# Pairwise field products with a three-layer tower: first layer in two halves, packed layer parts, VectorE's additions placed by the groups of sums

**Profiler page.** One profiled execution on the slowest core, in us unless ns is written; L12 is line 12 of the kernel. 1 busy time (PEld: TensorE's weight loads), 2 busy tenths in 40 slices (PEclk: granted clock), 3 DMA queues, 4 the chain that ended last, 5 costly groups with the idle time before them and its releaser, 6 DMA issues.

```text
span 1282.6 us, 20245 instructions
## 1 busy us (share of the span) xinstructions
PE 1200.2 (94%) x5952; PEld 418.2 (33%) x5952; DVE 1004.8 (78%) x880; ACT 741.8 (58%) x5301; POOL 604.8 (47%) x646
## 2 busy tenths in 40 slices
PE   0568999999999999999999999999999999999999
PEld 0222333333343333333343333333334333333333
DVE  0299998888827899998935989899971989999970
ACT  0102986755411887988522488798821288797741
POOL 7777777777726777425125777705322720000000
PEclk9889999999999999999999999999999999999999
DMA  6122333232302323222201322312211221111000
GB/s 200 27 68 60 77 77 76 69 77 72 79 25 56 77 77 76 66 59 51 74 25 41 77 77 76 77 52 76 66 41 25 57 59 51 50 58 50 18 1 0
DMA packets 42437, 77.56 MB, mean 60 GB/s; under 512 B 14916, under 2 KB 14916, under 8 KB 42184
## 3 DMA queue, kind: packets, MB, share of 16 engines
q1 hardware_dynamic: 21840, 55.26, 14.3%
q0 software_dynamic: 20480, 21.01, 8.4%
q10 hardware_dynamic: 8, 0.01, 0.0%
HBM read 76.22 MB, written 0.01 MB: 59 GB/s over the span
## 4 chain that ended last, share of the span: by engine, by line
PE 83%; DVE 7%; issue 5%; POOL 4%; DMA 0%; ACT 0%; DVEq 0%
PE t_ps L525 33%; PE z_ps L551 18%; PE t_ps L539 16%; PE t_ps L575 6%; DVE product L448 3%; PE x_ps L502 3%; POOL near_rows L310 2%; PE t_ps L587 2%; DVE far_product L463 2%; POOL rows L314 2%; DVE zb L472 2%; PE t_ps L518 1%; PE t_ps L578 1%; PE t_ps L526 1%; PE t_ps L595 1%
## 5 line engine op out<-in xcount | busy, mean ns | idle before, releaser
L448 DVE TENSOR_TENSOR product<-t_ps,q 128x1024 f32<-128x1024 f32 x504 | 600.8, 1217 | 142.4 <-PE t_ps L526 141.1
L353 ACT ACTIVATE far_product<-far_product 128x64 f32<-128x64 f32 x2544 | 608.8, 242 | 139.7 <-DVE far_product L463 139.5
L314 POOL DMA_INDIRECT rows<-tbl,ids_sb x512 | 483.2, 944 | 389.8 <-PE x_ps L502 239.0
L525 PE MATMUL t_ps<-q,w 64*128 64x512 f32 x1008 | 521.3, 620 | 19.7 <-DVE product L448 12.3
L526 PE MATMUL t_ps<-q,w 64*128 64x512 f32 x1008 | 523.0, 622 | 0.0
L353 ACT ACTIVATION_READ_ACCUMULATOR far_product<-far_product 128x1 f32 x2544 | 478.4, 188 | 0.0
L463 DVE TENSOR_TENSOR far_product<-t_ps,near_rows 128x1024 f32<-128x1024 f32 x256 | 310.9, 1215 | 86.8 <-PE t_ps L540 86.8
L539 PE MATMUL t_ps<-wf,q 64*128 64x512 f32 x512 | 273.4, 616 | 10.7 <-DVE product L448 5.8
L540 PE MATMUL t_ps<-wf,q 64*128 64x512 f32 x512 | 274.1, 617 | 0.0
L525 PEld LDWEIGHTS t_ps<-q,w 64*128 64x128 f32 x1008 | 167.0, 187 | 315.5 <-issue 168.7
L551 PE MATMUL z_ps<-product,ones 128*32 128x512 f32 x2096 | 259.0, 599 | 0.0
(11 more groups left out here) (39 smaller groups left out, 326.8 us busy)
## 6 DMA issues: line engine op xcount, KB each, us to landing
w<-w_steps SPq DMA_DIRECT2D x68, 512.0 KB
wf<-w_far SPq DMA_DIRECT2D x64, 256.0 KB, 2.7
rows<-tbl,ids_sb POOLq DMA_INDIRECT x512, 2.4
near_rows<-tbl,ids_sb POOLq DMA_INDIRECT x128, 2.5
w_sb<-w SPq DMA_DIRECT2D x1, 1792.0 KB, 9.8
w_sb<-w SPq DMA_DIRECT2D x1, 512.0 KB, 10.3
ids_sb<-ids SPq DMA_DIRECT2D x1, 240.0 KB, 8.8
z_last<-dense_t SPq DMA_DIRECT2D x1, 128.0 KB, 9.3
```

The lines of the kernel that those rows point to most:

```text
L314: nc.gpsimd.indirect_dma_start(rows[:, s, t, h * E:(h + 1) * E], None, tables[f], bass.IndirectOffsetOnAxis(idx, axis=0)).then_inc(rows_in ...
L353: last = nc.scalar.activation(products[:, j, :], products[:, j, :], ACT.Copy, accum_out=sums[:, j:j + 1])
L448: nc.vector.tensor_tensor(product[:, count % R_SLOTS, :, :], t_ps[:, SLOT_OF[c, n] % T_SLOTS, :, :], by, ALU.mult)\
L525: nc.tensor.matmul(out[:, 0, :], ws[0:64, :], x[0:64], start=True, stop=True)
```

**Old kernel.**

- time, median of 3 runs: 1283.68 us (1283.35 to 1284.17)
- the profiled execution: its time, its span: 1284.77 us, 1282.6 us
- TensorE (PE) busy, matmuls: 1200.2 us, 94%
- VectorE (DVE) busy: 1004.8 us, 78%
- ScalarE (ACT) busy: 741.8 us, 58%
- GpSimd (POOL) busy: 604.8 us, 47%
- chain that ended last, by engine: PE 83%, DVE 7%, issue 5%, POOL 4%
- mean granted TensorE clock: 0.995 of full speed

**Computes.**

```python
e = jnp.stack([tbl_f[ids[:, f]] for f in range(40)], axis=1)         # 2048 x 40 x 64
p, q = e[:, rowidx], e[:, colidx]                                    # the 780 pairs i < j
z = jnp.einsum('bie,fie,bif->bi', p, param, q)                       # 2048 x 780
h = jnp.concatenate([z, dense_ctx], axis=1)                          # 2048 x 796
h = jnp.maximum(h @ W_top1 + b_top1, 0.0)                            # 512
h = jnp.maximum(h @ W_top2 + b_top2, 0.0)                            # 256
y = h @ W_top3                                                       # 2048 x 1
```

**Modification.** The first layer runs in two halves of two pieces, at steps 7 and 12; the second layer moves to step 17, the third to 21. The last block of rows of the first layer (12 near sums and 16 dense rows) is copied by transfers to four groups of 32 partitions, one for each piece, and each piece multiplies its own group. The third layer is computed in four column groups of 32, each for 128 batch columns. VectorE's additions of far products are placed by a table, VECTOR_AT: for early far steps two steps after them, otherwise at the step at which every second group of sums stands.

```diff
+VECTOR_AT = {}
+for _c in range(CHUNKS):
+    for _b, (_k, _t) in enumerate(FAR):
+        if _k <= 8 if _c == 0 else _b < 9:
+            VECTOR_AT[_c, _b] = FAR_AT[_c][_b] + 2
+    for _first, _end in GROUPS[1::2]:
+        _n = due(_c, _end - 1)
+        _made = [_b for _b in range(NB) if FAR_AT[_c][_b] <= _n - 2 and (_c, _b) not in VECTOR_AT]
+        if _made and FAR_AT[_c][_made[-1]] > _n - 6:
+            VECTOR_AT[_c, _made[-1]] = _n
 def by_vector(c, b):
-    k, t = FAR[b]
-    return (k <= 8 if c == 0 else b < 7) or t == 3
+    return (c, b) in VECTOR_AT
...
-TURN_AT, LAYER_AT = 4, (8, 12, 16)
+TURN_AT, LAYER_AT = 4, (7, 12, 17, 21)
...
-        z_last = sb("z_last", [P, CHUNKS, B])
+        z_pack = sb("z_pack", [P, CHUNKS, B])
-        w3_sb = sb("w3_sb", [P, H2 // P])
+        w3_sb = sb("w3_sb", [P, H2 // P, 32])
-        y_sb = h1[0:1, 0, :]
+        y_sb = h1[:, 0, 0:P]
+        z_last = h1[:, H1 // P - 1, :]
...
+            def pack(c):
+                sp.wait_ge(z_ready, (c + 1) * NZ)
+                for m in range(H1 // P):
+                    for grp in range(3):
+                        to = 32 * m + grp * LAST_ROWS // 3
+                        sp.dma_start(z_pack[to:to + LAST_ROWS // 3, c, :],
+                                     z_last[32 * grp:32 * grp + LAST_ROWS // 3, :]).then_inc(packed, 16)
             for c in range(CHUNKS):
                 for n, (kind, i) in enumerate(ORDER[c]):
+                    if c > 0 and n == 2:
+                        pack(c - 1)
...
             def store(c):
                 act.wait_ge(layer_ps, (c + 1) * PIECES)
-                nc.scalar.copy(y_sb, piece_bank(c, PIECES - 1)[0:1, :]).then_inc(layer_sb, 1)
+                nc.scalar.copy(y_sb, piece_bank(c, PIECES - 1)[:, 0:P]).then_inc(layer_sb, 1)
                 act.wait_ge(layer_sb, (c + 1) * PIECES)
-                act.dma_start(y[:, c * B:(c + 1) * B], y_sb).then_inc(y_out, 16)
+                act.dma_start(y[:, c * B:(c + 1) * B].rearrange("o (t b) -> (o t) b", b=P), y_sb[0:P:32, :])\
+                   .then_inc(y_out, 16)
...
             for c in range(CHUNKS):                  # VectorE
                 for n, (kind, i) in enumerate(ORDER[c]):
+                    for b in range(NB):
+                        if VECTOR_AT.get((c, b)) == n:
+                            add_far(c, b)
                     if kind == "near":
                         near_product(c, n, i)
                     else:
                         far_products(c, n, i)
-                    if n > 0 and ORDER[c][n - 1][0] == "far" and by_vector(c, ORDER[c][n - 1][1]):
-                        add_far(c, ORDER[c][n - 1][1])
...
-            def layer1(c):
+            def layer1(c, half):
+                pieces = range(2 * half, 2 * half + 2)
...
+                wait_slot(PIECE_SLOT[c, 2 * half])
+                for m in pieces:
                     for j in range(NZALL - 1):
                         nc.tensor.matmul(piece_bank(c, m), w1_sb[:, j, m * P:(m + 1) * P], z[:, j, :],
                                          start=(j == 0), stop=False)
-                    rows_used = 96 + DENSE
-                    nc.tensor.matmul(piece_bank(c, m), w1_sb[0:rows_used, NZALL - 1, m * P:(m + 1) * P],
-                                     z_last[0:rows_used, c, :], start=False, stop=True).then_inc(layer_ps, 1)
+                pe.wait_ge(packed, 16 * 3 * (H1 // P) * (c + 1))
+                for m in pieces:
+                    rows_used = slice(32 * m, 32 * m + LAST_ROWS + DENSE)
+                    nc.tensor.matmul(piece_bank(c, m), w1_sb[rows_used, NZALL - 1, m * P:(m + 1) * P],
+                                     z_pack[rows_used, c, :], start=False, stop=True).then_inc(layer_ps, 1)
...
             def layer3(c):
-                    last = nc.tensor.matmul(piece_bank(c, PIECES - 1)[0:1, :], w3_sb[:, j:j + 1], h2[:, j, :],
-                                            start=(j == 0), stop=(j == H2 // P - 1))
+                    for t in range(ROWT):
+                        last = nc.tensor.matmul(piece_bank(c, PIECES - 1)[32 * t:32 * t + 32, 0:P], w3_sb[:, j, :],
+                                                h2[:, j, t * P:(t + 1) * P], start=(j == 0), stop=(j == H2 // P - 1))
```

More of the change, by code:

```diff
@@ L53 @@
 FAR_AT = [{b: n for n, (kind, b) in enumerate(order) if kind == "far"} for order in ORDER]
-def by_vector(c, b):
-    k, t = FAR[b]
-    return (k <= 8 if c == 0 else b < 7) or t == 3
[L63 to L69, removed]
 GROUP, LAG, FAR_LAG = 4, 2, 2
@@ L74 @@
 LAST_Z = 2 * NR // ZT * ZT
+LAST_ROWS = 2 * (2 * NR - LAST_Z)
 NZF = NB // ROWT * 2 * NF // P
@@ L111, with by_vector @@
 GROUPS = [(first, min(first + GROUP, NR)) for first in range(0, NR, GROUP)]
+VECTOR_AT = {}
[8 more added lines that the diff above has]
+            VECTOR_AT[_c, _made[-1]] = _n
+def by_vector(c, b):
+    return (c, b) in VECTOR_AT
+VECTOR_ADDED, SCALAR_ADDED = {}, {}
+for _c in range(CHUNKS):
+    for _b in range(NB):
+        _last = (_c, _b - 1) if _b else (_c - 1, NB - 1)
+        _v = by_vector(_c, _b)
+        VECTOR_ADDED[_c, _b] = VECTOR_ADDED.get(_last, 0) + _v
+        SCALAR_ADDED[_c, _b] = SCALAR_ADDED.get(_last, 0) + (not _v)
 def q_place(c, k):
@@ L154, in _slots @@
                 take((c - 1, 0), PIECE_SLOT, ("layer", (c - 1) * PIECES + 2))
+            if c > 0 and (n == LAYER_AT[1] or c == CHUNKS):
                 take((c - 1, 2), PIECE_SLOT, ("layer", (c - 1) * PIECES + 4))
-            if c > 0 and (n == LAYER_AT[1] or c == CHUNKS):
+            if c > 0 and (n == LAYER_AT[2] or c == CHUNKS):
                 take((c - 1, 4), PIECE_SLOT, ("layer", (c - 1) * PIECES + 6))
-            if c > 0 and (n == LAYER_AT[2] or c == CHUNKS):
+            if c > 0 and (n == LAYER_AT[3] or c == CHUNKS):
                 take((c - 1, 6), PIECE_SLOT, ("layer", (c - 1) * PIECES + 7))
@@ L211, in build @@
         dense_in = sem("dense_in")
+        packed = sem("packed")
         y_out = sem("y_out")
@@ L267, in _ @@
             sp.dma_start(ids_sb[:, ROWT:, :], by_row[:, ROWT:, :]).then_inc(more_ids_in, 16)
-            sp.dma_start(z_last[96:96 + DENSE, :, :], dense_t.rearrange("d (c b) -> d c b", b=B))\
-              .then_inc(dense_in, 16)
+            for m in range(H1 // P):
+                sp.dma_start(z_pack[32 * m + LAST_ROWS:32 * m + LAST_ROWS + DENSE, :, :],
+                             dense_t.rearrange("d (c b) -> d c b", b=B)).then_inc(dense_in, 16)
             sp.dma_start(w1_sb[:], w1).then_inc(layers_in, 16)
@@ L286, in _ @@
                             load_far_weights(use)
+            pack(CHUNKS - 1)
         @block.gpsimd
@@ L361, in keep_z @@
                 else:
-                    nc.scalar.copy(z_last[0:96, c, :], z_ps[0:96, :]).then_inc(z_ready, 1)
+                    nc.scalar.copy(z_last[0:96, :], z_ps[0:96, :]).then_inc(z_ready, 1)
             def keep_far(c):
@@ L379, in store, with first_layer @@
                 act.wait_ge(layer_ps, (c + 1) * PIECES)
-                nc.scalar.copy(y_sb, piece_bank(c, PIECES - 1)[0:1, :]).then_inc(layer_sb, 1)
+                nc.scalar.copy(y_sb, piece_bank(c, PIECES - 1)[:, 0:P]).then_inc(layer_sb, 1)
                 act.wait_ge(layer_sb, (c + 1) * PIECES)
-                act.dma_start(y[:, c * B:(c + 1) * B], y_sb).then_inc(y_out, 16)
-            def first_layer(c):
-                if c > 0:
+                act.dma_start(y[:, c * B:(c + 1) * B].rearrange("o (t b) -> (o t) b", b=P), y_sb[0:P:32, :])\
+                   .then_inc(y_out, 16)
+            def first_layer(c, half):
+                if c > 0 and half == 0:
                     act.wait_ge(y_out, c * 16)
                 act.wait_ge(layers_in, 80)
-                for m in range(H1 // P):
+                for m in range(2 * half, 2 * half + 2):
                     relu1(c, m)
@@ L411, in _ @@
                     if c > 0 and n == LAYER_AT[0]:
-                        first_layer(c - 1)
+                        first_layer(c - 1, 0)
                     if c > 0 and n == LAYER_AT[1]:
+                        first_layer(c - 1, 1)
+                    if c > 0 and n == LAYER_AT[2]:
                         second_layer(c - 1)
-                    if c > 0 and n == LAYER_AT[2]:
+                    if c > 0 and n == LAYER_AT[3]:
                         store(c - 1)
@@ L425, in _ @@
             keep_far(CHUNKS - 1)
-            first_layer(CHUNKS - 1)
+            first_layer(CHUNKS - 1, 0)
+            first_layer(CHUNKS - 1, 1)
             second_layer(CHUNKS - 1)
@@ L564, in turn_far @@
                 last.then_inc(far_turned, 1)
-            def layer1(c):
[L567 to L573, removed]
+            def layer1(c, half):
+                pieces = range(2 * half, 2 * half + 2)
+                if half == 0:
+                    pe.wait_ge(layers_in, 80)
+                    pe.wait_ge(dense_in, 16 * (H1 // P))
+                    pe.wait_ge(z_ready, (c + 1) * NZ)
```

(29 more changed lines are left out.)

**Estimate beforehand.** VectorE was taken as nearly always busy, starved at TensorE's groups of sums, with TensorE the limit in the layers. Savings of 11 + 3 + 6 = 20 us from the kernel before gave 1264 us, range 1250 to 1276.

**After the run.** Faster: a run takes 1.6% less time than it did.

| | before | after |
|---|---|---|
| median | 1283.93 us (1283.35 to 1284.59) | 1263.45 us (1262.81 to 1263.85) |
| profiled execution, span | 1282.6 us | 1261.6 us |
| ratio | | 0.984, 95% interval 0.9823 to 0.9857 |

The account below looks back on a forecast made before the run.

Parts of the forecast that it names:

- the places of VectorE's additions: At the groups of sums: additions placed where a group starves VectorE, 6 us in all.
- the packing: First layer's last part and third layer, on the path in three chunks and the tail: 4 x 2.7 = 11 us.
- the halves: First layer in halves: VectorE consumes a further two-step backlog, mostly eaten by sums; 1 us per chunk, 3 in all.
- the discount: At the sums: five more additions covered at 0.9 us give 4 us per chunk, half counted in three chunks: 6 us.
- By chance about half already did: Of some 13 additions per chunk now put where sums starve VectorE, about half already stood there before the change.
- The packing of the first layer: First layer's last part: four matmuls of 0.86 us become two concurrent pairs, 1.7 us less per chunk.
- The packing of the third layer: Third layer, 1.88 us, in column groups of 32: about 0.8 us, 1.0 less, on the path in three chunks and tail.
- The other side: Later additions hold far buffers, two restarts per layer each cost 2.7 us, nothing gained at sums: 1291 us; slower 0.04.
- The packing transfers: In the first layer: they hide behind the ten us of the first half's other matmuls.

**Why the prediction was right in its time, and wrong in its terms.**

The time, 1264 us, was met by 1263.45, with the range 1250 to 1276. The sum was 6 us for the places of VectorE's additions, 11 for the packing and 3 for the halves; alone, these parts measured 1.05%, 0.49% and 0.01% of about 1284 us by their ratios, that is 13.5, 6.3 and 0 us (14.1, 6.8 and 0.1 by the medians). Two terms were too large and one too small by about as much: that the sum came out within a microsecond was luck.

**The main cause: VectorE's additions fall where TensorE's sums would leave VectorE without work.** The prediction named this, and it holds. With the new places alone the kernel took 1270.97 us beside 1285.02. With as many additions, as evenly spread, but three to six steps ahead of the next group of sums, the otherwise changed kernel took 1294.49 us, 30 us more than with the change. Steps 27 to 187 of the third chunk (a step is one multiplication of VectorE; the layers stand before step 27) hold the same work in each kernel, fifteen additions among it; in them VectorE waited 16.1 us for TensorE before, 12.7 after and 21.7 with the additions away from the sums. When a group of sums comes up, VectorE has at most two steps of work left (2 x 1.13 us from start to start), and TensorE needs 1.85 us of sums and then about a microsecond for the next step (0.62 and 0.42), longer with a transposition between. An addition of 1.13 us close ahead of that fills the hole; three to six steps ahead it has been worked off before the hole opens. Bringing 28 additions of the four chunks close to the sums made steps 27 to 187 13.8 us shorter, 0.5 us each; taking some 50 away from there made them 31.5 us longer, 0.6 us each. An addition three steps or more ahead can also delay the very product that the sums wait for; no run separates that from the hole left open.

**The step that failed there is the discount.** "By chance about half already did" was right: in the second chunk seven of fourteen later additions stood at the step of a group of sums or two ahead of it, where the change has all fourteen (the fifteenth, at step 27, is the same in every kernel). The prediction then gave the rest, five additions at 0.9 us, 4 us per chunk, counted half of it, and left out the first chunk. Steps 27 to 187 became shorter by 2.9 us in the first chunk and by 3.7, 3.9 and 3.3 in the others, 13.8 in all. So the 4 us were nearly right, though by seven additions at about 0.5 us, and no row stood behind the halving or behind leaving out the first chunk.

**The place need not be exact.** The same additions at two steps behind their far step, none to two steps ahead of a group, took 1264.13 us, ratio 0.984 as for the change. What the change brought is the choice of products, not the exact position in VectorE's order.

**The packing of the first layer: the size was off.** I had two pairs of 0.86 us for four matmuls of 0.86 us, 1.7 us less per chunk. A packed pair takes 1.06 us. Of the full rows, 12 records took 5.35 us behind a step and 5.15 behind another piece in the kernel before,

```profile
351.21 5.35 PE t_ps L575 x12
356.56 0.86 PE t_ps L578 x2
357.42 5.15 PE t_ps L575 x12
```

and in the changed kernel the 24 of each half take 10.50, also those of the second half, which would be 10.30 at the lower price. So TensorE loses 0.2 us at each of these changes of its tile's shape, as it does on the first pair behind a group of sums (0.62 against 0.42 us). In the tail the whole layer went from 24.28 to 23.15 us, 1.13 us less, and with the packing alone VectorE's wait for it in the chunks shrank by the same 1.13, from 22.84 to 21.71. The Trainium skill, TensorEngine Tiling (Array Packing), under Key Properties, says that changing the tiling mode drains the engine; the trace shows no drain as such, but agrees in that each change costs, here 0.2 us.

**The packing of the third layer: wrong about the path.** I had it on the path in all four places, 1.0 us each. TensorE's part shrank by more than that, from 1.88 to 0.64 us, but in the kernel before VectorE is busy all through the third layer, and with the packing alone only 0.31 us a chunk came through (VectorE's wait behind it 0.93 us, where it was 1.24); in the changed kernel TensorE waits 0.62 us for VectorE right behind the layer instead. The same page of the Trainium skill, under PSUM Bottleneck, says that tiling speeds up TensorE but not the reading of results out of PSUM, the memory in which `t_ps` lies. These rows agree in part: what holds TensorE there is VectorE's multiplications, which read the steps' results out of `t_ps` and were not changed; the copy of the third layer's own result became shorter, 0.27 us for 0.57. In the tail ScalarE's second activation, hidden behind the layer's first matmul before, now lies open. ScalarE and TensorE there, after:

```profile
1258.03 0.69 ACT L404 ACTIVATE z<-t_ps,b_sb 128x512 f32<-128x512 f32 x1 [2.75 <-PE t_ps L624]
1258.77 0.43 PE L633 MATMUL t_ps<-z,w_sb 128*32 128x128 f32 x8 [0.42 <-ACT z L404]
...
1259.55 0.54 ACTq L411 DMA_DIRECT2D y<-h  x1
```

and before:

```profile
1278.58 1.88 PE L595 MATMUL t_ps<-z,w_sb 128*1 128x512 f32 x4
1278.69 0.69 ACT L375 ACTIVATE z<-t_ps,b_sb 128x512 f32<-128x512 f32 x1 [2.75 <-PE t_ps L587]
...
1281.10 0.21 ACTq L382 DMA_DIRECT2D y<-h  x1
```

From the last multiplication to the end the gain is 1.32 us, where 2.7 were forecast: the first layer takes 1.13 us less, the second 0.21 more behind the packed piece (7.08 for 6.87), the third with its wait for ScalarE 0.59 less (1.26 for 1.85), and the copy and output 0.19 more (2.31 for 2.12).

**The halves: nothing by themselves.** The prediction had 1 us a chunk for a second backlog that VectorE can consume. With the halves alone the kernel took 1283.81 us beside 1283.94, ratio 0.9999 (0.9989 to 1.0009): VectorE waits 12.06 and 11.92 us where it waited 22.84 and 0.42. The second half stands right behind a group of sums and the first only one step behind another, so little backlog is left for either; this was seen for the second, and judged too mildly. Beside the packing the aligned traces show 0.55 us a chunk for the halves. In part that is the third layer, which the halves moved from step 16 to 21: there, in the first chunk, its packing took VectorE's wait behind it from 0.71 to 0.17 us, where it took 0.31 at step 16. But the times of the kernel with and without the halves (1263.45 and 1265.46 us, ratios 0.984 and 0.9848 to their own before) do not separate; whether that much is real in the median stays open.

**The other side did not come.** The prediction's way to be wrong was 1291 us: later additions hold the far buffers, and each restart of a layer costs a step and a sum. Among VectorE's waits none is for a far buffer (on ScalarE it waits 0.6 us in all, for `own_q`), and with the halves alone two restarts cost nothing in sum (1283.81 us beside 1283.94). The packing transfers were hidden, as forecast: TensorE waits for none of them, and its only DMA waits are those for table rows (39.3 and 7.9 us).

**What to carry to other kernels.**

Where one engine hands results to another through a few buffers, a long stretch without a hand-over (sums, a layer) can open a hole in the receiver that its backlog does not fill. Work of the receiver that can be done at any time is worth most just ahead of such holes: here the difference between well and badly placed was 30 us of 1290 for equal work, some 0.6 us for each addition of 1.13. Price a saving on the sender by the receiver's idle time in that stretch, not by the sender's own records, and try each part of a mixed change alone: a total that comes out right can hide terms that do not.

**What the runs showed of the hardware that was not expected.**

Wherever the first layer's packing changes the shape of TensorE's tile, the change costs about 0.2 us each way (1.06 against 0.86 us for a packed pair of 28 rows; 10.50 against 2 x 5.15 us for the full rows of the second half; 7.08 against 6.87 us for the second layer behind a packed pair in the tail; and, without packing, 0.62 against 0.42 us for the first pair behind sums), so packing a short piece returns less than its own records say. The output transfer from four partitions kept ScalarE's issue for 0.54 us in the tail, where that from a single partition took 0.21.
